# Attention scores on 64-row halves of the TensorE array

## The chip, the cores and the metric

The kernel runs on one core of one Trainium2 chip. The metric is the device time of one execution in microseconds; the kernel before took 2372.79 us as the median of 3 runs (2371.71 to 2375.66).

## What is computed

The input is 128 graphs of 64 nodes with 384 features, and a weighted adjacency of 64 by 64 for each graph. A transformer layer with 8 heads (head size 48) comes first, then a two-layer graph convolution, each followed by a residual sum and a layer norm. The change is in the first part of the first layer:

```
q = split_heads(x @ wq + bq)
k = split_heads(x @ wk + bk)
v = split_heads(x @ wv + bv)
scores = einsum('bhqd,bhkd->bhqk', q, k) * 48 ** -0.5 + adj
ctx = softmax(scores) @ v ; x1 = rmsnorm(x + ctx @ wo + bo)
x2 = rmsnorm(x1 + silu(x1 @ w1 + b1) @ w2 + b2) ; x = layernorm(x + x2)
...
```

## The kernel before

The 8192 tokens are cut into 32 steps of 256 tokens, that is two tiles t of 128 tokens (two graphs each). `attention_block` runs the transformer layer as a hand-written software pipeline: each engine has a `body(i, a, f, e, n)`, and in one turn of the loop step `a` goes through attention, step `f = a - 1` through the feed-forward part (FFN), step `e = a - 2` through the last norms, and step `n = a + 1` is loaded. `pipeline` (L84) calls two turns ahead of a hardware loop and three behind it. The order of work on each engine is the order in which `body` calls its helpers; the engines meet through semaphores (`Signal`) only. Then a second block does the graph convolution; the change does not touch it.

In a turn, TensorE (PE) does: the output projection of `f`; `queries` (three chunks of 128 query features, feature-major), `keys` (three chunks), `values` for tile 0; `transpose_x1` for `f`; `values` for tile 1; `scores(a, 0)` and `scores(a, 1)` (L387); and then twelve FFN chunks (`hidden_chunk`, with `down` three chunks later), between which stand the transposes of the probabilities, the `contexts` (probabilities times values, L417) and the transposes of the heads. Products of activations with weights use three passes in a rounded 32-bit format (hi and lo parts); scores and contexts are in plain f32, and each such product shows as two PE instructions.

The 384 query features lie in three chunks of 128 rows (partitions). A head has 48, so heads 2 and 5 lie across two chunks. `PIECES` lists the 10 pairs of head and chunk. ScalarE (ACT, `query_pieces` L517) and VectorE (DVE, `query_pieces` L659) make of each chunk one masked copy per piece, in which the rows of all other heads are zero. ACT does chunks 0 and 2 (6 copies), DVE chunk 1 (4 copies). A score product then contracts over all 128 rows of a piece and of the key chunk; it does one graph's 64 queries (the stationary operand) and 64 keys (the moving one), and its output lies in one half of the partitions for graph g of the tile:

```
mm = pe.matmul(work[lanes, 2 + t, h * NODES:(h + 1) * NODES], q_piece[:, j, tokens],
               kT[:, PIECES[j][1], tokens], start=(j == own[0]), stop=(j == own[-1]))
```

So a tile has 10 pieces by 2 graphs, 20 products. Tile t's scores go to PSUM bank 2 + t of `work`, in which `values` of the same tile stood before; so each `scores(a, t)` waits for `v_copied` of its tile, which `copy_values` (DVE, L668) gives when the values are in SBUF. DVE then scales the scores and adds the adjacency (`bias_scores`, L675), takes the row maximum and subtracts it, and ACT takes the exponential. DVE's order there is `copy_values(a, 0)`, `left_x1T(f)`, `copy_values(a, 1)`, `bias_scores(a, 0)`, the peak of tile 0, `bias_scores(a, 1)`, the shift of tile 0, the peak of tile 1, and then the FFN's `gate_chunk`. `left_x1T` (L719) takes the low part of the transposed x1, after ACT's `round_x1T` (L555), after PE's `transpose_x1`.

`contexts` already works on quarters of the array: its 16 products of a tile (32 PE instructions) contract over 64 rows (one graph's keys), go round the four quarters (row half s, column half g), have 50 moving columns, and write the two row halves to two different banks.

PSUM is full: `work` has four banks, `hidden` two, and `y` two, where `down` adds up the FFN's result over the twelve chunks. `add_down` reads `y` at the end of a turn and gives `y_added`.

Of the kernel before, what the change touches and what calls it, by code (L numbers as in the profile page):

```python
# [13 lines left out]
P = 128  # L14
# [23 lines left out]

PIECES = [(h, c) for c in range(KC) for h in range(HEADS) if h * DH < (c + 1) * P and (h + 1) * DH > c * P]
NPIECE = len(PIECES)  # L40
# [8 lines left out]

C_MASK, C_BQ, C_BK, C_B1 = 0, NPIECE, 2 * NPIECE, 2 * NPIECE + KC  # L50
C_COLS = C_B1 + FC
# [4 lines left out]
S_Q = 0  # L56
S_K = S_Q + NPIECE * STEP
S_PROB = S_K + KC * STEP
S_PROBT = S_PROB + TILES * HEADS * NODES
S_V = S_PROBT + TILES * HEADS * NODES  # L60
S_SWAP = S_V + TILES * HEADS * DV
# [40 lines left out]
def attention_block(nc, x, xT, adj, weights, cols, rows, ident, mid, scratch, next_weights, next_in):  # L102
# [3 lines left out]
    with ctx:  # L106
# [24 lines left out]

        q_piece = scratch[:, S_Q:S_K].rearrange("p (j n) -> p j n", n=STEP)
        kT = scratch[:, S_K:S_PROB].rearrange("p (k n) -> p k n", n=STEP)
        prob = scratch[:, S_PROB:S_PROBT].rearrange("p (t h n) -> p t h n", t=TILES, n=NODES)
        probT = scratch[:, S_PROBT:S_V].rearrange("p (t j n) -> p t j n", t=TILES, n=P)
        v = scratch[:, S_V:S_SWAP].rearrange("p (t h d) -> p t h d", t=TILES, d=DV)
# [182 lines left out]
        def _(pe):  # L319
# [66 lines left out]
            def scores(a, t):  # L386
                pe.wait_ge(v_copied.sem, v_copied.upto(a, t))  # L387
                if t == 0:
                    pe.wait_ge(k_copied.sem, k_copied.upto(a))
                    pe.wait_ge(q_act.sem, q_act.upto(a))  # L390
                    pe.wait_ge(q_dve.sem, q_dve.upto(a))
                for h in range(HEADS):
                    own = [j for j, (head, _) in enumerate(PIECES) if head == h]
                    for j in own:
                        for g in range(2):
                            lanes = slice(g * NODES, (g + 1) * NODES)
                            tokens = slice(t * P + g * NODES, t * P + (g + 1) * NODES)
                            mm = pe.matmul(work[lanes, 2 + t, h * NODES:(h + 1) * NODES], q_piece[:, j, tokens],
                                           kT[:, PIECES[j][1], tokens], start=(j == own[0]), stop=(j == own[-1]))
                mm.then_inc(s_ready.sem, 1)  # L400
# [59 lines left out]
            def body(i, a, f, e, n):  # L460
# [12 lines left out]
                for c in range(FC):  # L473
                    if f is not None:
                        hidden_chunk(f, c)
                        if c >= LAG:
                            down(f, c - LAG)
                    if a is not None:
# [11 lines left out]
                if f is not None:  # L490
                    for c in range(FC - LAG, FC):
                        down(f, c)

# [3 lines left out]
        def _(act):  # L497
# [6 lines left out]
            act.wait_ge(const_in, 32)  # L504
            act.wait_ge(consts, 5)

# [10 lines left out]
            def query_pieces(a, m):  # L517
                act.wait_ge(q_ready.sem, q_ready.upto(a, m))
                if m == 0:
                    act.wait_ge(s_ready.sem, s_ready.upto(a - 1))  # L520
                own = [j for j, (_, c) in enumerate(PIECES) if c == m]
                for j in own:
                    ins = act.activation(q_piece[:, j, :], work[:, m, 0:STEP], ACT.Identity,
                                         bias=col[:, C_BQ + j:C_BQ + j + 1], scale=col[:, C_MASK + j:C_MASK + j + 1])
                ins.then_inc(q_act.sem, 1)
# [101 lines left out]
        def _(dve):  # L627
            for s in (xT_left, q_dve, v_copied, s_biased, s_peak, s_shifted, c_share, c_scaled,
# [7 lines left out]

            dve.tensor_tensor(col[:, C_BQ:C_BQ + NPIECE], col[:, C_BQ:C_BQ + NPIECE], col[:, C_MASK:C_MASK + NPIECE],
                              ALU.mult).then_inc(consts, 1)
            dve.tensor_scalar(col[:, C_B1:C_B1 + FC], col[:, C_B1:C_B1 + FC], 0.5, None, ALU.mult)\
# [5 lines left out]
            dve.wait_ge(consts, 5)  # L645

# [12 lines left out]
            def query_pieces(a, m):  # L659
                dve.wait_ge(q_ready.sem, q_ready.upto(a, m))  # L660
                dve.wait_ge(s_ready.sem, s_ready.upto(a - 1))
                own = [j for j, (_, c) in enumerate(PIECES) if c == m]
                for j in own:
                    ins = dve.tensor_scalar(q_piece[:, j, :], work[:, m, 0:STEP], col[:, C_MASK + j:C_MASK + j + 1],
                                            col[:, C_BQ + j:C_BQ + j + 1], ALU.mult, ALU.add)
                ins.then_inc(q_dve.sem, 1)
# [777 lines left out]
def lay_out(inputs):  # L1444
# [7 lines left out]
    def columns(b):  # L1452
        return b.reshape(-1, P).T
# [3 lines left out]
    l1 = {k[7:]: a for k, a in v.items() if k.startswith("L1_gnn_")}  # L1457
    feature = [c * P + np.arange(P) for _, c in PIECES]
    piece_mask = np.stack([(f // DH == h) for (h, _), f in zip(PIECES, feature)], 1).astype(np.float32)
    node = np.arange(P)[:, None] % NODES  # L1460
# [6 lines left out]
        "adj": v["adj"].reshape(TOKENS, NODES),  # L1467
        "weights0": np.concatenate([chunks(w) for w in (l0["wq"], l0["wk"], l0["wv"][:, CTX_FEATURE],
                                                         l0["wo"][CTX_FEATURE], l0["w1"], l0["w2"])], 1),
        "cols0": np.concatenate([piece_mask, np.stack([l0["bq"][f] for f in feature], 1)]  # L1470
                                + [columns(l0["bk"]), columns(l0["b1"])], 1),
        "rows0": np.broadcast_to(np.stack([l0[b] for b in ("bo", "alpha1", "gamma1", "b2", "alpha2", "gamma2")]
# [22 lines left out]
```

## Time and profile before

| | us |
|---|---|
| median of 3 runs | 2372.79 (2371.71 to 2375.66) |
| the profiled execution | 2373.78 |
| its span | 2372.0 |
| PE busy, and weight loads | 2277.4 (96%), 2144.1 (90%) |
| DVE, ACT, POOL busy | 1556.8, 1163.4, 637.9 |
| mean granted TensorE clock | 0.981 of full |

Times are microseconds from the start of the span unless marked ns. In a timeline a row stands for a run of like instructions: its start, its length, the engine, the line, the operation, and how many; behind it, in brackets, how long the engine had been idle before and who released it. PE instructions overlap in the array, so a run's length is the distance between the starts of the first and last instruction plus the duration of the last. PEld is the loading of the stationary operand, which overlaps PE. "x80" for the two tiles of scores is 40 products in two instructions each.

### The profile page before, as it was taken

How to read it: one execution, taken by the hardware profiler on the slowest of the kernel's cores; microseconds unless marked ns; L12 is line 12 of the kernel's file. 1: busy time of each engine (PE TensorE's matmuls, PEld its weight loads, DVE VectorE, ACT ScalarE, POOL GpSimd, SP SyncE). 2: the span in 40 equal slices, each digit the busy share in tenths (PEclk: the TensorE clock that was granted, in tenths of full speed). 3: DMA queues.
4: the chain of work that ended last, by engine and by line, in shares of the span. 5: the costliest groups of instructions: out<-in, count | busy, mean ns of one | idle time of the engine just before them, and what ended most of it. 6: DMA issues, size and time to landing. Idle time of an engine off the chain costs nothing. (4 is left out here: it accounts for less than half of the span.)

```text
span 2372.0 us, 59668 instructions
## 1 busy us (share of the span) xinstructions
PE 2277.4 (96%) x20416; PEld 2144.1 (90%) x20416; DVE 1556.8 (66%) x3521; ACT 1163.4 (49%) x2812; POOL 637.9 (27%) x868
## 2 busy tenths in 40 slices
PE   5999999999999999999999997599999999999995
PEld 5999999999999999999999997588988888898894
DVE  5656656656656756756666664467777777777774
ACT  5555555555555555565565554333433333343342
POOL 0212211211211211211211211134444443444443
PEclk8999999999999999999999999799999999999997
DMA  5011111111111101101101102222322232232231
GB/s 182 24 33 31 35 32 31 35 32 31 35 32 32 35 26 37 35 24 39 35 24 39 34 20 74 74 66 77 89 80 75 78 94 75 74 94 76 75 86 56
DMA packets 118084, 127.83 MB, mean 54 GB/s; under 512 B 36128, under 2 KB 114336, under 8 KB 117792
## 3 DMA queue, kind: packets, MB, share of 16 engines
q1 hardware_dynamic: 118048, 127.37, 18.4%
q8 instruction: 20, 0.33, 0.1%
q14 instruction: 16, 0.13, 0.0%
HBM read 70.44 MB, written 25.17 MB: 40 GB/s over the span
## 5 line engine op out<-in xcount | busy, mean ns | idle before, releaser
L1107 PE MATMUL g_banks<-g_w_hi,g_hT_hi 128*128 128x384 f32 x1152 | 405.0, 352 | 12.3 <-issue 10.7
L730 DVE SCALAR_TENSOR_TENSOR gate<-tanh,half 128x256 f32<-128x256 f32 x384 | 163.5, 426 | 381.4 <-ACT tanh L566 377.5
L1107 PE MATMUL g_banks<-g_w_lo,g_hT_hi 128*128 128x384 f32 x1152 | 390.6, 339 | 0.0
L1107 PE MATMUL g_banks<-g_w_hi,g_hT_lo 128*128 128x384 f32 x1152 | 390.2, 339 | 0.0
L564 ACT ACTIVATE half<-hidden,col 128x256 f32<-128x256 f32 x384 | 182.6, 475 | 344.2 <-PE hidden L330 344.1
L330 PE MATMUL hidden<-x1T_hi,w_hi 128*128 128x256 f32 x1152 | 349.1, 303 | 2.1 <-DVE x1T_lo L722 2.1
L330 PE MATMUL hidden<-x1T_lo,w_hi 128*128 128x256 f32 x1152 | 324.9, 282 | 0.0
L330 PE MATMUL hidden<-x1T_hi,w_lo 128*128 128x256 f32 x1152 | 324.2, 281 | 0.0
L828 POOL TENSOR_SCALAR power<-power 128x2 f32<-128x2 f32 x64 | 14.1, 221 | 1085.2 <-ACT squares L552 1085.2
L456 PE MATMUL y<-w_hi,h_hi 128*128 128x384 f32 x768 | 262.2, 341 | 0.0
L456 PE MATMUL y<-w_hi,h_lo 128*128 128x384 f32 x768 | 259.5, 338 | 0.0
L456 PE MATMUL y<-w_lo,h_hi 128*128 128x384 f32 x768 | 259.1, 337 | 0.0
L1107 PEld LDWEIGHTS g_banks<-g_w_hi,g_hT_hi 128*128 128x128 f32 x1152 | 217.9, 189 | 15.6 <-issue 11.7
L330 PEld LDWEIGHTS hidden<-x1T_hi,w_hi 128*128 128x128 f32 x1152 | 217.3, 189 | 13.3 <-issue 2.5
L330 PEld LDWEIGHTS hidden<-x1T_lo,w_hi 128*128 128x128 f32 x1152 | 218.9, 190 | 0.0
L1107 PEld LDWEIGHTS g_banks<-g_w_lo,g_hT_hi 128*128 128x128 f32 x1152 | 218.4, 190 | 0.0
L1107 PEld LDWEIGHTS g_banks<-g_w_hi,g_hT_lo 128*128 128x128 f32 x1152 | 217.6, 189 | 0.0
L330 PEld LDWEIGHTS hidden<-x1T_hi,w_lo 128*128 128x128 f32 x1152 | 217.6, 189 | 0.0
L1309 DVE TENSOR_TENSOR g_side<-g_banks,g_row 128x384 f32<-128x384 f32 x256 | 142.3, 556 | 101.5 <-PE g_banks L1107 100.7
L566 ACT ACTIVATE tanh<-hidden,col 128x256 f32<-128x256 f32 x384 | 180.4, 470 | 0.0
L330 PE MATMUL work<-xT_hi,w_hi 128*128 128x256 f32 x576 | 160.3, 278 | 15.0 <-DVE xT_lo L656 15.0
L736 DVE TENSOR_TENSOR h_lo<-gate,h_hi 128x256 fp32r<-128x256 f32 x384 | 161.4, 420 | 4.7
(137 smaller groups left out, 5292.9 us busy)
## 6 DMA issues: line engine op xcount, KB each, us to landing
g_acc<-g_itself SPq DMA_DIRECT2D x256, 96.0 KB, 2.1
xT_in<-in_xT SPq DMA_DIRECT2D x32, 384.0 KB, 3.1
x_in<-in_x SPq DMA_DIRECT2D x32, 384.0 KB, 3.1
mid<-normed SPq DMA_DIRECT2D x32, 384.0 KB, 2.5
g_m_in<-mid SPq DMA_DIRECT2D x32, 384.0 KB, 3.3
g_m_res<-mid SPq DMA_DIRECT2D x32, 384.0 KB, 3.7
out<-g_result SPq DMA_DIRECT2D x32, 384.0 KB, 2.5
scratch<-scratch SPq DMA_DIRECT2D x128, 50.0 KB, 1.9
```

The source lines that it names most:

```text
L330: mm = pe.matmul(out, left[u](k), right[w](k), start=(n == 0), stop=(n == len(terms) - 1))
L456: mm = pe.matmul(y[:, t, 0:D], hh[:, c % DEPTH, t * P:(t + 1) * P], ww[:, W2 + c, :], start=(c == 0 and n == 0), stop=(c == FC - 1 and n = ...
L564: act.activation(half[:, c % 2, :], hidden[:, c % 2, 0:STEP], ACT.Identity, bias=col[:, C_B1 + c:C_B1 + c + 1], scale=0.5)
L566: act.activation(tanh[:, c % 2, :], hidden[:, c % 2, 0:STEP], ACT.Tanh, bias=col[:, C_B1 + c:C_B1 + c + 1], scale=0.5).then_inc(h_tanh.sem, 1)
L730: dve.scalar_tensor_tensor(out=gate[:, c % 2, :], in0=tanh[:, c % 2, :], scalar=1.0, in1=half[:, c % 2, :], op0=ALU.add, op1=ALU.mult).the ...
L736: dve.tensor_tensor(h_lo[:, c % DEPTH, :], gate[:, c % 2, :], h_hi[:, c % DEPTH, :].bitcast(F32), ALU.subtract)\
L828: pool.tensor_scalar(power[:, :], power[:, :], 1.0 / D, RMS_EPS, ALU.mult, ALU.add).then_inc(ready.sem, 1)
L1107: mm = pe.matmul(banks[:, 3 + n % 3, 0:D], x[:, k, t * P:(t + 1) * P], w[:, r + k, :], start=(q == 0), stop=(q == len(terms) - 1))
L1309: dve.tensor_tensor(dst, banks[:, 3 + n % 3, 0:D], row[:, R_BIAS + l * MATS + m, :], ALU.add)\
```

## The change

The query and key features are put into another order on the host (`QK_FEATURE`). Each chunk of 128 rows now holds two halves of 64: a half has one whole head in 48 rows, and 16 rows of a head that is spread over the three chunks. The lower halves carry heads 0 to 3, the upper ones heads 4 to 7. A head that lies whole takes one product of 48 rows in its half, and the spread one takes three of 64 rows, in which a masked copy of the queries is zero outside the 16 rows. A tile has 24 products instead of 20, and they go round the quarters of the array: row half r, column half g.

Query copies are now two per chunk (a plain scaled one and a masked one), 6 instead of 10: ACT 4 instead of 6, DVE 2 instead of 4. The scale of the scores goes into them, so that `bias_scores` is an addition only. The two row halves write to two banks: for tile 0 these are the two banks of `y`, for tile 1 banks 2 and 3 of `work`. `scores(a, 0)` now waits for `y_added` of step a - 2 and no longer for `v_copied`; `scores(a, 1)` waits for `v_copied` of both tiles; the first `down` of a turn waits for `s_biased` of tile 0; `contexts(a, 0)` waits for `s_biased` of tile 1. One constant more is worked out on DVE at the start (`consts` 6 instead of 5), and the place of `v` in `scratch` moves.

```diff
+ROWS_OF = HEADS // 2
+PART = HALF - DH
+QK_FEATURE = np.array([f for c in range(KC) for r in range(2)
+                       for f in [*range((r * ROWS_OF + c) * DH, (r * ROWS_OF + c + 1) * DH),
+                                 *range((r * ROWS_OF + KC) * DH + c * PART, (r * ROWS_OF + KC) * DH + (c + 1) * PART)]])
...
-        scored = work[:, 2:4, :].rearrange("p b (h n) -> p b h n", n=NODES)
+        scored = [b.rearrange("p b (h n) -> p b h n", n=NODES) for b in (y[:, :, 0:ROWS_OF * NODES],
+                                                                          work[:, 2:4, 0:ROWS_OF * NODES])]
...
             def scores(a, t):
-                pe.wait_ge(v_copied.sem, v_copied.upto(a, t))
                 if t == 0:
+                    pe.wait_ge(y_added.sem, y_added.upto(a - 2))
                     pe.wait_ge(k_copied.sem, k_copied.upto(a))
                     pe.wait_ge(q_act.sem, q_act.upto(a))
                     pe.wait_ge(q_dve.sem, q_dve.upto(a))
...
+                else:
+                    pe.wait_ge(v_copied.sem, v_copied.upto(a))
+                pe.sem_inc(passed_pe, 1)
+                for h in range(ROWS_OF):
+                    parts = [(0, h, DH)] if h < KC else [(1, c, HALF) for c in range(KC)]
+                    for n, (w, c, size) in enumerate(parts):
+                        for r in range(2):
+                            features = slice(r * HALF, r * HALF + size)
+                            for g in range(2):
+                                lanes = slice(g * NODES, (g + 1) * NODES)
+                                tokens = slice(t * P + g * NODES, t * P + (g + 1) * NODES)
+                                mm = pe.matmul(scored[t][lanes, r, h, :], q_piece[features, w, c, tokens],
+                                               kT[features, c, tokens], start=(n == 0), stop=(n == len(parts) - 1))
                 mm.then_inc(s_ready.sem, 1)
...
                 if t == 0:
-                    pe.wait_ge(s_biased.sem, s_biased.upto(a, 0))
+                    pe.wait_ge(s_biased.sem, s_biased.upto(a, 1))
...
-            def down(f, c):
+            def down(f, c, a):
...
                     pe.wait_ge(y_added.sem, y_added.upto(f - 1))
+                    if a is not None:
+                        pe.wait_ge(s_biased.sem, s_biased.upto(a, 0))
...
-                dve.scalar_tensor_tensor(out=prob[:, t, :, :], in0=scored[:, t, :, :], scalar=QK_SCALE,
-                                         in1=near[:, t, None, :].broadcast_to([P, HEADS, NODES]),
-                                         op0=ALU.mult, op1=ALU.add).then_inc(s_biased.sem, 1)
+                dve.tensor_tensor(prob[:, t, :, :].rearrange("p (b h) n -> p b h n", b=2), scored[t],
+                                  near[:, t, None, None, :].broadcast_to([P, 2, ROWS_OF, NODES]), ALU.add).then_inc(s_biased.sem, 1)
```

PE in the loop's turn, from the values of tile 1 to the first FFN chunk (`work`, `y` and `hidden` are PSUM; `scratch` holds query pieces and keys); the kernel before:

```order
L330 MATMUL work<-w_hi,xT_hi 128x384 [waits a_k_copied]
...
L398 MATMUL work<-scratch 64x64 [waits a_q_act,a_q_dve,a_k_copied,a_v_copied]
L398 MATMUL work<-scratch 64x64 x19
L398 MATMUL work<-scratch 64x64 [waits a_v_copied]
L398 MATMUL work<-scratch 64x64 x19
L442 REGISTER_ALU [waits a_w_left]
L444 ISA [waits a_x1T_left,a_x1T_rounded]
L330 MATMUL hidden<-x1T_hi,w_hi 128x256 [waits a_h_tanh]
```

and the same place now:

```order
L335 MATMUL work<-w_hi,xT_hi 128x384 [waits a_k_copied]
...
L393 ISA
L408 MATMUL y<-scratch 64x64 [waits a_q_dve,a_q_act,a_y_added,a_k_copied]
L408 MATMUL y<-scratch 64x64 x23
L408 MATMUL work<-scratch 64x64 [waits a_v_copied]
L408 MATMUL work<-scratch 64x64 x23
L452 REGISTER_ALU [waits a_w_left]
L454 ISA [waits a_x1T_left,a_x1T_rounded]
L335 MATMUL hidden<-x1T_hi,w_hi 128x256 [waits a_h_tanh]
```

Tile 0's scores no longer stand behind `v_copied` and go to `y`; the wait for both tiles' values stands between the two tiles, ahead of tile 1's 24 products and of the FFN.

DVE in the loop's turn, from the query copies to the bias of tile 0 (`res` holds x1); the kernel before:

```order
L664 TENSOR_SCALAR scratch<-work,col 128x256 [waits a_s_ready,a_q_ready]
L664 TENSOR_SCALAR scratch<-work,col 128x256 x3
L714 SCALAR_TENSOR_TENSOR res<-res,scale,row 128x384 [waits a_rms1]
...
L672 TENSOR_TENSOR scratch<-work,row 128x8x48 [waits a_row_in,a_c_ready,a_v_ready]
L721 ISA [waits a_x1T_rounded]
L722 TENSOR_TENSOR x1T_lo<-work,x1T_hi 128x768 [waits a_h_ready]
L669 REGISTER_ALU
L672 TENSOR_TENSOR scratch<-work,row 128x8x48 [waits a_row_in,a_c_ready,a_v_ready]
L677 ISA [waits a_s_ready]
L679 SCALAR_TENSOR_TENSOR scratch<-work,near 128x512 [waits a_pT_ready,a_near_loaded]
```

and now:

```order
L676 TENSOR_SCALAR scratch<-work,col 128x256 [waits a_s_ready,a_q_ready]
L678 TENSOR_SCALAR scratch<-work,col 128x256
L727 SCALAR_TENSOR_TENSOR res<-res,scale,row 128x384 [waits a_rms1]
...
L686 TENSOR_TENSOR scratch<-work,row 128x8x48 [waits a_row_in,a_c_ready,a_v_ready]
L734 ISA [waits a_x1T_rounded]
L735 TENSOR_TENSOR x1T_lo<-work,x1T_hi 128x768 [waits a_h_ready]
L683 REGISTER_ALU
L686 TENSOR_TENSOR scratch<-work,row 128x8x48 [waits a_row_in,a_c_ready,a_v_ready]
L691 ISA [waits a_s_ready]
L693 TENSOR_TENSOR scratch<-y,near 128x512 [waits a_pT_ready,a_near_loaded]
```

Two query copies are gone, and the bias of tile 0 reads `y`; the order is otherwise as it was, and the copy of tile 1's values still stands behind the low part of x1T.

## Rows read from the trace of the kernel before

**Rows 1.** The page: PE's busy time, then the 40 equal slices of the span.

```profile
PE 2277.4 (96%) x20416; PEld 2144.1 (90%) x20416; DVE 1556.8 (66%) x3521; ACT 1163.4 (49%) x2812; POOL 637.9 (27%) x868
PE   5999999999999999999999997599999999999995
PEclk8999999999999999999999999799999999999997
```

**Rows 2.** Busy times by window: from-to, length, PE, PEld, DVE, ACT, POOL, clock, DMA, GB/s.

```profile
65.06:1408.00 1342.94, 1342.92 (x13018) 1305.79 (x13016) 852.22 (x1801) 763.83 (x1887) 257.97 (x328) 1.00 0.11 32
```

**Rows 3.** Timeline of PE in one turn, around the scores and the first `down`.

```profile
331.16 0.34 PE L330 MATMUL work<-w_hi,xT_lo 128*128 128x384 f32 x1
331.43 2.55 PE L398 MATMUL work<-scratch 128*64 128x64 f32 x80
333.91 0.39 PE L330 MATMUL hidden<-x1T_hi,w_hi 128*128 128x256 f32 x1
...
338.60 0.42 PE L456 MATMUL y<-w_hi,h_hi 128*128 128x384 f32 x1
```

**Rows 4.** Timeline of PE in the same turn, around the contexts of tile 0.

```profile
344.68 0.34 PE L456 MATMUL y<-w_hi,h_lo 128*128 128x384 f32 x1
344.95 0.68 PE L429 MATMUL work<-scratch 64*64 64x50 f32 x32
345.56 0.39 PE L330 MATMUL hidden<-x1T_hi,w_hi 128*128 128x256 f32 x1
```

**Rows 5.** Lines L398 and L429: durations ns (least/median/most), first and last start.

```profile
L398 PE MATMUL work<-scratch x2560: 222/222/271, 26.0 to 1408.2; 128*64 128x64 f32 x197
L429 PE MATMUL work<-scratch x2048: 218/218/341, 36.1 to 1425.0; 64*64 64x50 f32 x187
```

**Rows 6.** Timeline of DVE in the same turn, from the low part of x1T on.

```profile
330.99 0.96 DVE L722 TENSOR_TENSOR x1T_lo<-work,x1T_hi 128x768 fp32r<-128x768 f32 x1
331.87 0.55 DVE L672 TENSOR_TENSOR scratch<-work,row 128x384 f32<-128x384 f32 x1
333.03 0.69 DVE L679 SCALAR_TENSOR_TENSOR scratch<-work,near 128x512 f32<-128x512 f32 x1 [0.62 <-PE work L398]
...
334.96 0.68 DVE L689 TENSOR_TENSOR scratch<-scratch,peak 128x512 f32<-128x512 f32 x1
...
336.39 0.43 DVE L730 SCALAR_TENSOR_TENSOR gate<-tanh,half 128x256 f32<-128x256 f32 x1 [0.15 <-ACT tanh L566]
...
337.90 0.42 DVE L736 TENSOR_TENSOR h_lo<-gate,h_hi 128x256 fp32r<-128x256 f32 x1
```

**Rows 7.** Timelines of the other copies: `y` read, query copies, rounding of x1T.

```profile
318.46 1.02 DVE L742 TENSOR_TENSOR res<-y,res 128x384 f32<-128x384 f32 x2 [1.97 <-PE y L456]
...
323.80 2.83 ACT L523 ACTIVATE scratch<-work,col 128x256 f32<-128x256 f32 x6
...
324.20 1.90 DVE L664 TENSOR_SCALAR scratch<-work,col 128x256 f32<-128x256 f32 x4
...
330.05 0.81 ACT L558 ACTIVATE x1T_hi<-work 128x768 fp32r<-128x768 f32 x1 [1.82 <-PE work L382]
```

**Rows 8.** Timeline of the first turn: a DVE result and the PE instruction that waits for it.

```profile
42.95 0.56 DVE L697 TENSOR_TENSOR heads_out<-work,share 128x384 f32<-128x384 f32 x1
...
43.56 0.50 PEld L436 LDWEIGHTS work<-idn,heads_out 128*128 128x128 f32 x3 [1.38 <-DVE heads_out L697]
```

**Rows 9.** Timeline of PE: the scores of the second and of the last step.

```profile
62.58 2.55 PE L398 MATMUL work<-scratch 128*64 128x64 f32 x80
...
1405.83 2.55 PE L398 MATMUL work<-scratch 128*64 128x64 f32 x80
```

**Rows 10.** Timeline of the first turn: the scores, their bias, a rounding of late weights.

```profile
26.04 2.55 PE L398 MATMUL work<-scratch 128*64 128x64 f32 x80
...
27.47 0.69 DVE L679 SCALAR_TENSOR_TENSOR scratch<-work,near 128x512 f32<-128x512 f32 x1 [0.77 <-PE work L398]
...
34.62 0.84 ACT L510 ACTIVATE w_hi<-res 128x768 fp32r<-128x768 f32 x1 [1.08 <-DMA res<-in_weights]
```

More of the change, by code:

```diff
@@ L36 @@
 CTX_EPS = 1e-12
-PIECES = [(h, c) for c in range(KC) for h in range(HEADS) if h * DH < (c + 1) * P and (h + 1) * DH > c * P]
-NPIECE = len(PIECES)
 HALF = P // 2
 PAIRS = HEADS // 2
+ROWS_OF = HEADS // 2
[3 more added lines that the diff above has]
+                                 *range((r * ROWS_OF + KC) * DH + c * PART, (r * ROWS_OF + KC) * DH + (c + 1) * PART)]])
 DV = DH + 2
@@ L48 @@
 WROWS = W2 + FC
-C_MASK, C_BQ, C_BK, C_B1 = 0, NPIECE, 2 * NPIECE, 2 * NPIECE + KC
+C_PART, C_BQ, C_BP, C_BK, C_B1 = 0, 1, 1 + KC, 1 + 2 * KC, 1 + 3 * KC
 C_COLS = C_B1 + FC
@@ L56 @@
 S_Q = 0
-S_K = S_Q + NPIECE * STEP
+S_K = S_Q + 2 * KC * STEP
 S_PROB = S_K + KC * STEP
 S_PROBT = S_PROB + TILES * HEADS * NODES
-S_V = S_PROBT + TILES * HEADS * NODES
+S_FREE = S_PROBT + TILES * HEADS * NODES
+S_V = max(S_FREE, W1 // 2 * 2 * D)
 S_SWAP = S_V + TILES * HEADS * DV
@@ L130, in attention_block @@
         near = sb("near", [P, TILES, NODES])
[L132 removed]
+        q_piece = scratch[:, S_Q:S_K].rearrange("p (w k n) -> p w k n", w=2, n=STEP)
         kT = scratch[:, S_K:S_PROB].rearrange("p (k n) -> p k n", n=STEP)
         prob = scratch[:, S_PROB:S_PROBT].rearrange("p (t h n) -> p t h n", t=TILES, n=NODES)
[L135 removed]
+        probT = scratch[:, S_PROBT:S_FREE].rearrange("p (t j n) -> p t j n", t=TILES, n=P)
         v = scratch[:, S_V:S_SWAP].rearrange("p (t h d) -> p t h d", t=TILES, d=DV)
@@ L391, in scores @@
                     pe.wait_ge(q_dve.sem, q_dve.upto(a))
[L392 to L399, printed above, removed]
+                else:
[11 more added lines that the diff above has]
+                                               kT[features, c, tokens], start=(n == 0), stop=(n == len(parts) - 1))
                 mm.then_inc(s_ready.sem, 1)
@@ L476, in body @@
                         if c >= LAG:
-                            down(f, c - LAG)
+                            down(f, c - LAG, a)
                     if a is not None:
@@ L491, in body @@
                     for c in range(FC - LAG, FC):
-                        down(f, c)
+                        down(f, c, a)
             pipeline(pe, body)
@@ L504, in _ @@
             act.wait_ge(const_in, 32)
-            act.wait_ge(consts, 5)
+            act.wait_ge(consts, 6)
             def round_late(m):
@@ L520, in query_pieces @@
                     act.wait_ge(s_ready.sem, s_ready.upto(a - 1))
[L521 to L524, printed above, removed]
+                act.activation(q_piece[:, 0, m, :], work[:, m, 0:STEP], ACT.Identity, bias=col[:, C_BQ + m:C_BQ + m + 1],
+                               scale=QK_SCALE)
+                ins = act.activation(q_piece[:, 1, m, :], work[:, m, 0:STEP], ACT.Identity,
+                                     bias=col[:, C_BP + m:C_BP + m + 1], scale=col[:, C_PART:C_PART + 1])
                 ins.then_inc(q_act.sem, 1)
@@ L635, in _ @@
             dve.wait_ge(const_in, 32)
-            dve.tensor_tensor(col[:, C_BQ:C_BQ + NPIECE], col[:, C_BQ:C_BQ + NPIECE], col[:, C_MASK:C_MASK + NPIECE],
+            dve.tensor_tensor(col[:, C_BP:C_BP + KC], col[:, C_BQ:C_BQ + KC], col[:, C_PART:C_PART + 1].broadcast_to([P, KC]),
                               ALU.mult).then_inc(consts, 1)
+            dve.wait_ge(consts, 4)
+            dve.tensor_scalar(col[:, C_BQ:C_BQ + KC], col[:, C_BQ:C_BQ + KC], QK_SCALE, None, ALU.mult).then_inc(consts, 1)
             dve.tensor_scalar(col[:, C_B1:C_B1 + FC], col[:, C_B1:C_B1 + FC], 0.5, None, ALU.mult)\
@@ L644, in _ @@
                                   ALU.subtract).then_inc(w_left, 1)
-            dve.wait_ge(consts, 5)
+            dve.wait_ge(consts, 6)
             def left_late(m):
@@ L661, in query_pieces @@
                 dve.wait_ge(s_ready.sem, s_ready.upto(a - 1))
[L662 to L665, printed above, removed]
+                dve.tensor_scalar(q_piece[:, 0, m, :], work[:, m, 0:STEP], QK_SCALE, col[:, C_BQ + m:C_BQ + m + 1],
+                                  ALU.mult, ALU.add)
+                ins = dve.tensor_scalar(q_piece[:, 1, m, :], work[:, m, 0:STEP], col[:, C_PART:C_PART + 1],
+                                        col[:, C_BP + m:C_BP + m + 1], ALU.mult, ALU.add)
                 ins.then_inc(q_dve.sem, 1)
@@ L1457, in lay_out @@
     l1 = {k[7:]: a for k, a in v.items() if k.startswith("L1_gnn_")}
-    feature = [c * P + np.arange(P) for _, c in PIECES]
-    piece_mask = np.stack([(f // DH == h) for (h, _), f in zip(PIECES, feature)], 1).astype(np.float32)
+    part = np.where(np.arange(P)[:, None] % HALF >= DH, QK_SCALE, 0.0).astype(np.float32)
+    zero = np.zeros((P, KC), np.float32)
     node = np.arange(P)[:, None] % NODES
@@ L1467, in lay_out @@
         "adj": v["adj"].reshape(TOKENS, NODES),
-        "weights0": np.concatenate([chunks(w) for w in (l0["wq"], l0["wk"], l0["wv"][:, CTX_FEATURE],
+        "weights0": np.concatenate([chunks(w) for w in (l0["wq"][:, QK_FEATURE], l0["wk"][:, QK_FEATURE], l0["wv"][:, CTX_FEATURE],
                                                          l0["wo"][CTX_FEATURE], l0["w1"], l0["w2"])], 1),
-        "cols0": np.concatenate([piece_mask, np.stack([l0["bq"][f] for f in feature], 1)]
-                                + [columns(l0["bk"]), columns(l0["b1"])], 1),
+        "cols0": np.concatenate([part, columns(l0["bq"][QK_FEATURE]), zero, columns(l0["bk"][QK_FEATURE]),
+                                 columns(l0["b1"])], 1),
         "rows0": np.broadcast_to(np.stack([l0[b] for b in ("bo", "alpha1", "gamma1", "b2", "alpha2", "gamma2")]
```

## The prediction

> **What bounds the kernel now.** I first read the page's totals and slices: PE is busy in 96% of the span, and from the second slice to the end of the attention block its digit is 9, at the full granted clock (2.4 GHz) [rows 1]. The window from the first FFN chunk to the last step's scores says it sharply: of 1342.94 us PE is busy for 1342.92, while DVE has 852 and ACT 764 [rows 2]. So in the turns of the loop nothing but PE's own order sets the time, and a microsecond that PE saves per turn is one that the turn saves, until a wait takes its place. Turns come every (1405.83 - 62.58) / 30 = 44.78 us [rows 9]. The second block is not touched.
>
> Next I looked at the scores in the timeline. The last value product starts at 331.16, the 80 score instructions start at 331.43, and the first FFN instruction at 333.91 [rows 3]: the scores cost the turn 2.48 us. The last one starts 0.222 us before the run's end [rows 5], at 333.76, so 79 steps take 2.33 us, **29.5 ns an instruction**, and 0.15 us later the FFN goes on.
>
> Then the nearest thing to the new scores, the contexts: also plain f32, also quarters of the array, in the same round of row and column halves, with two banks. Their 32 instructions run from 344.95 for 0.68 us, the last taking 0.218 [rows 4, 5]: (0.68 - 0.218) / 31 = **14.9 ns an instruction**, and the next product starts at 345.56, also 0.15 after the last start. Half of 29.5 is 14.75. The contexts stream 50 columns and the old scores 64, but both load 64 columns of weights; if the stream set the pace, the contexts would be at 29.5 / 2 x 50 / 64 = 11.5. So what paces both looks like the weight load, and it overlaps between row halves.
>
> **The change, part by part.**
>
> *Score instructions.* Per turn 2 tiles x 24 products x 2 instructions = 96 instead of 80. I take 14.9 ns each, the contexts' pace. Bounds: 14.9 x 64 / 50 = 19.1 ns if the stream does set it, and 14.75 below.
>
> *The wait for the values.* Before, tile 1's first score started at 331.43 + 40 x 0.0295 = 332.61; the copy of tile 1's values on DVE ends at 331.87 + 0.55 = 332.42 [rows 6], so the wait was hidden by tile 0's scores. Now tile 0 is through with its issue at 331.43 + 48 x 0.0149 = 332.15. PE follows a DVE result at 0.05 us: copy end 42.95 + 0.56 = 43.51, weight load 43.56 [rows 8]. Tile 1 so starts at 332.47, after a new stall of **0.32 us**. Behind it in PE's queue stands the whole FFN of the turn. Can the copy come earlier? It stands on DVE behind the low part of x1T (330.99 to 331.95), which follows ACT's rounding (330.05 to 330.86), which had waited 1.82 us for PE's own transposes [rows 6, 7]. All this hangs on PE's order, not on DVE's load, and the change does not move it.
>
> *Sum of a turn.* Tile 1 from 332.47, 47 x 0.0149 = 0.70 to its last start at 333.17, plus 0.15: the FFN starts at 333.32 instead of 333.91, **0.59 us** saved. At 19.1 ns it is 332.47 + 0.90 + 0.15 = 333.52, 0.39 saved. Steps 1 to 31 have this form: 31 x 0.59 = **18.3 us**, or 12.1 at the slow end.
>
> *Query copies.* ACT's six take 2.83 us, DVE's four 1.90 [rows 7], so about 0.94 and 0.95 go. I price this at nothing: PE does not wait for them (rows 2 leave it 0.02 us of idle time in 30 turns), being busy with the key and value products meanwhile. What follows on both engines, the rounding of x1T, waits for PE as shown. If PE's cover were gone it would be worth these 0.9 us; it is not.
>
> *Bias of tile 0.* One two-input addition over 512 elements in place of a scaled one; the subtraction of the peak, of the same size, takes 0.68 like the bias's 0.69 [rows 6]; nothing. It used to start 0.45 us after tile 0's last score start (331.43 + 39 x 0.0295 = 332.58; 333.03). Now that start is at 332.13, so the bias can start at 332.58, just behind the value copy. DVE's row of biases, peaks and shift thus moves up by 0.45 us and the FFN by 0.59. The first gate had 0.15 us of slack [rows 6], which just covers the 0.14. PE feels the gate only at `down`, at 338.60, with the low part ready at 338.32 [rows 3, 6]. Nothing, and 0.1 us a turn if the cover fails, 3 us in all.
>
> *Other new waits.* `y_added` is given by 319.48 [rows 7], 12 us before the scores. The first `down` waits for the bias of tile 0 (done by about 333.3), some five microseconds before; `contexts(a, 0)` for that of tile 1, over nine. Nothing. No DMA is added or moved past another; SP and POOL keep their order, and the swap of values hangs on the same value copy.
>
> *Start.* One 3-column operation more on DVE, where the shortest DVE row here, with 256 columns, takes 0.42 us [rows 6]. In the first turn the scores begin at 26.04 and DVE waits 0.77 us for them; the bias may start up to 0.4 us sooner, but that turn then waits for late weights by DMA, 1.08 us in one place [rows 10]. Between 0.4 gained and 0.4 lost; I take nothing.
>
> Sum: 18.3 us off the profiled execution's 2373.78, that is 2355.5. The median of the runs is 1.0 us under that execution, so I forecast **2354.5 us** (-0.8%).
>
> **The rivals.**
>
> 1. *The forecast's mechanism at a smaller gain.* The 19.1 ns pace leaves 12.1 us, and DVE's lost slack takes up to 3 more: 2361 to 2364. Against the pace: the comparison with 11.5 ns above.
>
> 2. *No wait appears,* because the value copy comes sooner than I think: 95 x 0.0149 + 0.15 = 1.57 us instead of 2.48, 0.91 a turn, 28 us, 2344. Against it: the chain PE, ACT, DVE ahead of the copy, without a gap on DVE from 330.99 to 332.42 [rows 6].
>
> 3. *The row halves do not overlap for these products, and it gets slower.* If the pace stays 29.5 ns an instruction, 96 take 95 x 0.0295 + 0.15 = 2.95 us, 0.47 more a turn: +14.7 us, 2387.5. The point that decides is the pace at which 95 steps fill the old 2.33 us: 24.5 ns. What could do it: three of a half's products accumulate into the same place one round apart, and weights of 48 and 64 rows alternate, neither of which the contexts do. Against it: the old scores also accumulated two pieces, one after the other, at an even pace.
>
> 4. *A floor per instruction near 24.5 ns,* so that more and smaller instructions bring nothing: 2373. The contexts' 14.9 ns speak against any such floor in this mode. The Trainium skill, "TensorE: Matmul & The Clock Gate", section "Back-to-back issue gap", gives matmuls of 1 to 64 columns about 60 cycles, some 25 ns, however small; an estimate by it is 95 x 25 ns + 0.15 = 2.53 us, no gain at all. The trace disagrees with it, the old scores standing just above that floor and the contexts well below.
>
> **How the numbers follow.** Forecast with its near sizes 0.72; rival 1, 0.10; rival 2, 0.06; rival 3, 0.07; rival 4 and other ends near no change, 0.05. A measurement of this kernel tells about 0.2% (4.7 us) from nothing. Faster is the forecast with rivals 1 and 2: 0.88; same 0.05; slower 0.07. The range leaves out rivals 2, 3 and 4 (0.18). It goes down to 2348: the forecast with a stall 0.1 us shorter than read (3.1), 0.4 from the first turn, and 2.9, as far as one run before stood above the median. It goes up to 2364, rival 1 with both of its losses.
>
> **What would show it.** Right: the score line has 96 PE instructions a turn on 64x64 quarters at 14 to 16 ns; PE gets a new row of waits, scores for the copy of the values on DVE, 31 times about 0.3 us; turns come every 44.2 us; the query copies fall to 4 and 2 a turn with no trace in the time. Wrong: an instruction pace above 19 ns; no such wait, or one much longer, in which case the copy has moved; PE waiting for gates or low parts of the FFN after the scores; or a pace by 30 ns and turns of more than 45 us.

## The result, and the profile after

The changed kernel takes 2357.32 us (median of 4 runs, 2355.7 to 2357.43) against 2372.6 of the kernel before on the same chip (2371.71 to 2375.66): a ratio of 0.9929, 95% interval 0.9917 to 0.9941. That is 15 us by the medians, where 18.3 had been forecast. The profiled execution took 2357.37, its span 2355.6.

The page's totals and slices have hardly moved against [rows 1]; PE's share is the same 96%:

```profile
PE 2255.4 (96%) x20928; PEld 2119.0 (90%) x20928; DVE 1553.3 (66%) x3458; ACT 1138.9 (48%) x2748; POOL 637.5 (27%) x868
```

The 512 PE instructions more are 16 in each of the 32 steps: four products more in each of two tiles, two instructions a product. What happened stands in PE's timeline of one turn, around the scores (to be held against [rows 3]):

```profile
327.32 0.34 PE L335 MATMUL work<-w_hi,xT_lo 128*128 128x384 f32 x1
327.59 0.93 PE L408 MATMUL y<-scratch 48*64 48x64 f32 x48
328.70 0.93 PE L408 MATMUL work<-scratch 48*64 48x64 f32 x48 [0.19 <-DVE scratch L686]
329.56 0.39 PE L335 MATMUL hidden<-x1T_hi,w_hi 128*128 128x256 f32 x1
...
334.11 0.33 PE L468 MATMUL y<-w_hi,h_hi 128*128 128x384 f32 x1
```

The 48 instructions of a tile run for 0.93 us, of which the last one's 0.218 are its own duration: (0.93 - 0.218) / 47 = 15.1 ns an instruction, against 29.5 before and 14.9 in the contexts [rows 4, 5]. Tile 0 could hand over at 327.59 + 48 x 0.0151 = 328.32; tile 1 starts at 328.70. The new stall is 0.38 us long. The bracket shows only 0.19 of it, because the profile counts PE as busy until the last instruction's modelled end. From the first score to the first FFN instruction it is 1.97 us instead of 2.48.

DVE in the same turn (against [rows 6]):

```profile
327.13 0.96 DVE L735 TENSOR_TENSOR x1T_lo<-work,x1T_hi 128x768 fp32r<-128x768 f32 x1 [0.40 <-ACT x1T_hi L570]
328.01 0.55 DVE L686 TENSOR_TENSOR scratch<-work,row 128x384 f32<-128x384 f32 x1
328.75 0.69 DVE L693 TENSOR_TENSOR scratch<-y,near 128x512 f32<-128x512 f32 x1 [0.20 <-PE y L408]
```

The copy of tile 1's values ends at 328.56 and PE goes on 0.14 us later. In the waits of PE from the second step to the end of the attention block, a view that names who released whom and gives total, count and longest, there is one new row:

```profile
PE work L408 <- DVE scratch L686: 5.5, 29, 0.2
```

Turns now come every 371.77 - 327.59 = 44.18 us by the first scores of two successive turns. The next table has every stage of a turn from PE's timeline, as the distance between the first instruction of one stage and that of the next, for the two kernels and those experiments that need it. "Queries, keys" are 54 products of 256 columns; "FFN" is everything from the first FFN chunk to the next turn's first output product, contexts and transposes included. Each row is one turn; the medians over the 27 or 28 steady turns of each profile lie within 0.03 us of it. Only in e8 do turns differ by more: 43.78 and 43.85 us alternate (28.62 and 28.69 in the FFN), with a mean of 43.82.

| us of a turn | output | queries, keys | values, x1T | scores | FFN | turn |
|---|---|---|---|---|---|---|
| before | 3.15 | 6.14 | 3.88 | 2.48 | 29.12 | 44.77 |
| changed | 3.14 | 6.42 | 3.91 | 1.97 | 28.75 | 44.19 |
| old addresses (e1) | 3.14 | 6.15 | 3.88 | 1.99 | 28.98 | 44.14 |
| before, shifted (e7) | 3.16 | 6.47 | 3.91 | 2.48 | 29.07 | 45.09 |
| banks exchanged (e2) | 3.14 | 6.41 | 5.02 | 1.57 | 28.77 | 44.91 |
| row half outside (e3) | 3.14 | 6.41 | 3.90 | 2.51 | 28.78 | 44.74 |
| values first (e4) | 3.14 | 6.41 | 3.91 | 1.77 | 28.84 | 44.07 |
| and shift later (e5) | 3.15 | 6.41 | 3.90 | 1.77 | 28.78 | 44.01 |
| copies as before (e6) | 3.15 | 6.41 | 3.91 | 1.97 | 28.83 | 44.27 |
| x1T moved (e8) | 3.14 | 6.15 | 3.88 | 1.99 | 28.63 | 43.79 |
| best (e9) | 3.14 | 6.15 | 3.88 | 1.77 | 28.68 | 43.62 |
| every product (e10) | 3.14 | 6.41 | 3.91 | 1.97 | 28.76 | 44.20 |
| before, x1T moved (e11) | 3.14 | 6.15 | 3.88 | 2.48 | 28.82 | 44.47 |

So the changed kernel saves 0.58 us a turn, very nearly the 0.59 that were forecast, but not where the forecast had them: the scores give 0.51, queries and keys cost 0.28 and the FFN gives 0.37, and neither of these two was in the prediction (values and x1T cost 0.03 more). The instructions of both are the same as before.

Over 31 turns that is 18.0 us. In the profiles, the second block's first PE instruction, after its wait for the loaded rows, comes 17.9 us sooner:

```profile
1497.53 1.52 PE L1069 MATMUL g_banks<-g_idn,g_m_in 128*128 128x128 f32 x6 [18.82 <-DMA g_m_in<-mid]
...
1505.81 0.66 PE L1107 MATMUL g_banks<-g_w_hi,g_hT_hi 128*128 128x384 f32 x1 [4.32 <-issue]
```

in the kernel before, and in the changed one:

```profile
1479.59 1.51 PE L1082 MATMUL g_banks<-g_idn,g_m_in 128*128 128x128 f32 x6 [19.42 <-DMA g_m_in<-mid]
...
1489.12 0.66 PE L1120 MATMUL g_banks<-g_w_hi,g_hT_hi 128*128 128x384 f32 x1 [5.57 <-issue]
```

That 18.0 and 17.9 agree so closely is chance: from the fifth turn on the mean saving is 0.56 us a turn, 17.3 over 31 turns, and most of the rest comes from three longer turns (44.97, 44.82 and 44.99 us) near the start of the kernel before. Of the 17.9, 1.25 us are gone again a few rows later, where PE stood for 5.57 us instead of 4.32 before its first large product with nothing in the profile to name as the cause. The change does not touch that place. With the old addresses (run e1 below) the same wait is 5.19 us, and it is 4.32 in e10, which differs from the changed kernel in nothing but the order of the score products. Why it differs is open.

### The profile page after: what moved, and what is told of

It reads as the page before. It is cut to its first block and busy times, and to the rows that moved or that the text cites. A ratio compares the mean times of both kernels' runs of the same rounds, so it can differ in the third digit from the quotient of the medians.

```text
span 2355.6 us, 60628 instructions
## 1 busy us (share of the span) xinstructions
PE 2255.4 (96%) x20928; PEld 2119.0 (90%) x20928; DVE 1553.3 (66%) x3458; ACT 1138.9 (48%) x2748; POOL 637.5 (27%) x868
```

## The experiments

**The wait for the values.** The banks of the two tiles are exchanged, so that tile 0 has to wait for the values.

```diff
-(y[:, :, 0:ROWS_OF * NODES], work[:, 2:4, 0:ROWS_OF * NODES])
+(work[:, 2:4, 0:ROWS_OF * NODES], y[:, :, 0:ROWS_OF * NODES])
 # scores, tile 0
-pe.wait_ge(y_added.sem, y_added.upto(a - 2))
+pe.wait_ge(v_copied.sem, v_copied.upto(a))
 # scores, tile 1
-pe.wait_ge(v_copied.sem, v_copied.upto(a))
+pe.wait_ge(y_added.sem, y_added.upto(a - 2))
 # down, first chunk
-pe.wait_ge(s_biased.sem, s_biased.upto(a, 0))
+pe.wait_ge(s_biased.sem, s_biased.upto(a, 1))
```

> The changed kernel with the two tiles' PSUM banks exchanged: tile 0's scores go to work and wait for the copies of both tiles' values, tile 1's go to y. Theory, the value copy on DVE is what releases the scores: tile 0 starts about 1.1 us after the last value product instead of 0.27, PE stands still for about 0.9 us there, and a turn takes about 0.72 us more than 44.20, that is 44.9 and 2379 us in all, no better than before. Rival, the wait for the values is minor and the gain comes from the halves alone: 44.2 to 44.4 us a turn, 2357 to 2363.

It took 2379.93 us, the kernel before 2372.86 on that chip, and a turn 44.91 us. PE's timeline:

```profile
332.56 0.34 PE L335 MATMUL work<-w_hi,xT_lo 128*128 128x384 f32 x1
333.93 0.93 PE L408 MATMUL work<-scratch 48*64 48x64 f32 x48 [1.04 <-DVE scratch L686]
334.65 0.92 PE L408 MATMUL y<-scratch 48*64 48x64 f32 x48
335.50 0.39 PE L335 MATMUL hidden<-x1T_hi,w_hi 128*128 128x256 f32 x1
```

The scores alone are at their shortest here, 1.57 us for 96 instructions, and start 1.37 us after the last value product instead of 0.27 (1.1 had been expected; the cost of the turn came out as expected). All that the halves gain is lost in one wait, and this one run is 7 us longer than the kernel before. The place of the first scores in the FFN's banks is thus worth 0.72 us a turn, more than the whole gain of the change.

**Alternating row halves.** The loop over the row half is put outside the loop over the heads.

```diff
-for h in range(ROWS_OF):
-    for n, (w, c, size) in enumerate(parts):
-        for r in range(2):
+for r in range(2):
+    for h in range(ROWS_OF):
+        for n, (w, c, size) in enumerate(parts):
```

> The changed kernel with the same 24 products of a tile in another order: all of the lower row half, then all of the upper one, instead of in turn. Theory, instructions of two row halves overlap only when they alternate: the pace goes from 14.9 to about 29.5 ns an instruction, the scores of a turn take about 2.95 us instead of 1.97, the wait for the values vanishes behind tile 0, and all of it takes about 30 us more, 2387. Rival, the pace comes from the smaller products themselves (64 rows or fewer): 14.9 ns stays, 2357.

2373.03 us (one time), a turn of 44.74. The first theory is right in the pace and wrong in the time. The last 17 instructions of the second tile's upper half run with nothing beside them:

```profile
333.16 0.69 PE L408 MATMUL work<-scratch 48*64 48x64 f32 x17
333.78 0.38 PE L335 MATMUL hidden<-x1T_hi,w_hi 128*128 128x256 f32 x1
```

The last of them takes 0.218 of this itself: (0.69 - 0.218) / 16 = 29.5 ns an instruction, as for the products of 128 rows in the kernel before. The rival is out: products of 48 and 64 rows are no faster by themselves (the column halves take turns in all three kernels). What brings 29.5 to 15.1 is the alternation of the row halves.

That the scores nevertheless take 2.51 us and not 2.95 lies in the places where one half follows the other. There the next half starts while the last instructions of the one before it are still running, as at the seam of the two tiles:

```profile
331.27 1.32 PE L408 MATMUL y<-scratch 48*64 48x64 f32 x44
332.40 0.27 PE L408 MATMUL work<-scratch 48*64 48x64 f32 x2
332.43 0.23 PE L408 MATMUL y<-scratch 64*64 64x64 f32 x2
```

The four halves of a turn start at 331.27, 331.80, 332.40 and 332.93, that is 0.53 to 0.60 us apart, where 24 instructions at 29.5 ns would take 0.71. Three such seams bring the mean over the 95 steps to 24.8 ns. With 96 instead of 80 instructions the overlap at the seams eats itself up (2.51 against 2.48 us), so in this kernel all of the gain is the overlap of the two row halves. The wait for the values did not vanish, as the theory had it: tile 1 starts 0.14 us after the copy's end at 332.26, as in the changed kernel.

The Trainium skill says of small products, in "TensorE: Matmul & The Clock Gate", section "The mechanism", that a weight load overlaps with running products only if it is in another row group. The paces of the scores agree with it: 29.5 ns in one row half, 15.1 in two. That it is the load, and not another part of the instruction, that overlaps is not shown by any run here, and the trace does not bear out the "only" for larger products: with PE busy for 96% of the span and PEld for 90%, most loads for 128 rows run beside a product on the same rows. The floor of about 25 ns that the prediction cited from the Trainium skill shows at neither place: 29.5 lies above it, 15.1 below.

**A finer alternation.** The row half changes at every product instead of every second one (the loop over the graphs g outside the loop over r).

> The changed kernel with the row half changing at every product (lower, upper, lower, upper) instead of at every second one. If only alternation counts, the pace stays 14.9 to 15.1 ns an instruction and a turn 44.2 us, 2357. If the column halves must follow one another within a row half for two loads to overlap, the pace goes up, by as much as to the 24.8 ns seen without alternation: 0.1 to 0.5 us a turn, 2360 to 2373.

2354.13 us (one time), scores of 1.97 us, a turn of 44.20. That the two halves take turns counts; how finely does not, between one and two. (The 24.8 ns in this expectation is the mean of the run before, seams included.)

**The same instructions at other places in memory.** The changed kernel has 22 constant columns where there were 35. These are 52 bytes of a partition, and with the alignment all buffers that are allocated behind them lie 64 bytes lower. Run e1 gives the columns back, unused.

```diff
-C_COLS = C_B1 + FC
+PAD = 13
+C_COLS = C_B1 + FC + PAD
...
-                                 columns(l0["b1"])], 1),
+                                 columns(l0["b1"]), np.zeros((P, PAD), np.float32)], 1),
```

> The changed kernel with 13 unused columns behind its constants, so that every buffer behind them lies where it lay before the change (64 bytes further on); nothing else differs. Between the two profiles the query and key products went from 6.15 to 6.41 us a turn, and FFN chunks 0 to 3 with the first down from 5.81 to 5.59, though their instructions are the same. Theory A, the addresses do it: queries and keys back to 6.15 us, chunks 0 to 3 with the first down back to about 5.8, turns of about 44.26 us instead of 44.20. Theory B, the work of the other engines beside them does it: both stay as in the changed kernel, 6.41 and 5.59, turns of 44.20 us.

2354.61 us (2353.54 to 2355.72, 4 runs; the ratio to before is 0.9922, 0.9906 to 0.9939). The queries' first product and the values' first product, in the changed kernel:

```profile
361.45 0.28 PE L335 MATMUL work<-xT_hi,w_hi 128*128 128x256 f32 x1
...
367.86 0.33 PE L335 MATMUL work<-w_hi,xT_hi 128*128 128x384 f32 x1
```

and with the old addresses:

```profile
360.75 0.28 PE L336 MATMUL work<-xT_hi,w_hi 128*128 128x256 f32 x1
...
366.89 0.33 PE L336 MATMUL work<-w_hi,xT_hi 128*128 128x384 f32 x1
```

6.41 us against 6.14 for 54 products, 118.7 ns each against 113.7: theory A, the addresses, holds for queries and keys. In the FFN it holds in part: of the 0.37 us that the FFN had gained, 0.23 go with the addresses and 0.14 stay. The turn of 44.14 is neither theory's. The two effects of the shift nearly cancel, which is why the changed kernel's total looked as forecast.

The 0.14 that stay are two waits of PE in the kernel before, which are all but gone with the change. They show in the loads of the stationary operand (PEld), which come every 0.12 us around them. At the start of the fourth FFN chunk and at the first `down` they come 0.22 and 0.21 us behind the load ahead, in the kernel before:

```profile
337.20 0.19 PEld L330 LDWEIGHTS hidden<-x1T_hi,w_lo 128*128 128x128 f32 x1
337.42 0.19 PEld L330 LDWEIGHTS hidden<-x1T_hi,w_hi 128*128 128x128 f32 x1
...
338.36 0.19 PEld L330 LDWEIGHTS hidden<-x1T_hi,w_lo 128*128 128x128 f32 x1
338.57 0.19 PEld L456 LDWEIGHTS y<-w_hi,h_hi 128*128 128x128 f32 x1
```

and 0.15 and 0.12 us behind it with the change at the same addresses (e1):

```profile
331.91 0.19 PEld L336 LDWEIGHTS hidden<-x1T_hi,w_lo 128*128 128x128 f32 x1
332.06 0.19 PEld L336 LDWEIGHTS hidden<-x1T_hi,w_hi 128*128 128x128 f32 x1
...
333.01 0.19 PEld L336 LDWEIGHTS hidden<-x1T_hi,w_lo 128*128 128x128 f32 x1
333.13 0.19 PEld L469 LDWEIGHTS y<-w_hi,h_hi 128*128 128x128 f32 x1
```

The fourth chunk writes to the bank of `hidden` that the second one had, and so waits until ACT has taken the tanh of that: its load comes 0.05 us after the tanh's end (337.37 in the kernel before). The first `down`'s comes 0.25 us after the end of DVE's low part (338.32) in the kernel before and in both of its variants below, e7 and e11. The products follow: the step behind the first product takes 0.214 instead of 0.129 us in the fourth chunk, and 0.257 instead of 0.178 at the first `down` (medians of 28 turns), together 0.16.

**The same shift on the kernel before** (16 more unused columns):

> The kernel before with 16 unused columns behind its constants, so that the buffers behind them lie 64 bytes further on; nothing else differs. Theory A (addresses): queries and keys slow down from 6.15 to about 6.41 us a turn and FFN chunks 0 to 3 with the first down speed up from 5.81 to about 5.59, if 64 bytes on does what 64 bytes back did. Theory B (the other engines' work): both stay, turns of 44.78 us.

2382.7 us (one time), 9.8 slower than the kernel before on that chip (2372.86). Queries and keys went to 6.47 us as theory A has it. The FFN did not follow it, with 29.07 against 29.12, and 5.79 instead of the expected 5.59 for chunks 0 to 3 with the first `down`: 64 bytes up is not in every stage what 64 bytes down is.

**One buffer's place.** Run e8 is the run with the old addresses and a gap ahead of x1T, the moving operand of the FFN's first products:

```diff
+        unused = sb("unused", [P, 24])
         x1T_hi = sb("x1T_hi", [P, KC, STEP], F32R)
```

> The changed kernel with the 13 unused columns (old addresses) and 96 unused bytes ahead of x1T, so that x1T lies 64 bytes past a multiple of 128 as xT does in the kernel before; nothing else differs from the run with the old addresses. Theory, products of 256 columns run at 114 ns when the moving buffer lies so, and at 117 to 120 elsewhere: an FFN chunk of nine takes 1.02 us instead of 1.05 to 1.08, a turn 0.3 to 0.6 us less than 44.14, 2337 to 2346. Rival, what counted for the queries and keys is another buffer's place (the weights' distance, the copies' targets): turns stay at 44.1 us, 2354.

2345.12 us (2344.64 to 2345.32, 4 runs; ratio 0.9877, 0.986 to 0.9893), a turn of 43.82 in the mean, 0.30 less than without the gap (44.12). The size is the lower end of what I expected, and the theory's 114 ns come in one part of the FFN only: the steps within its second chunk are 113.5 ns in the mean (119.9 in e1), those within its eighth, tenth and twelfth 117.3 (119.7 to 119.9). So the place counts, but not by the rule I had in mind. Since the FFN's later buffers move along with x1T, which of them matters was not separated.

**The same gap in the kernel before:**

> The kernel before with 96 unused bytes ahead of x1T, nothing else. If the place of x1T counts by itself, as between the two runs of the changed kernel that differ in it (0.35 us a turn): turns of 44.4 us, 2361 to 2363. If the gain needs the changed kernel: 44.77 us, 2372.

2364.8 us (2362.73 to 2366.82, 4 runs; ratio 0.9961, 0.9946 to 0.9976), a turn of 44.47 us, 0.30 less, as in e8 and a little less than expected, with the FFN at 28.82 instead of 29.12. A gap of 96 bytes that no instruction reads or writes makes the old kernel 9 us faster, over half of what the whole change brings.

**The order on DVE.** The copy of tile 1's values goes ahead of the low part of x1T:

```diff
                 if a is not None:
                     copy_values(a, 0)
+                    copy_values(a, 1)
                 if f is not None:
                     left_x1T(f)
                 if a is not None:
-                    copy_values(a, 1)
                     bias_scores(a, 0)
```

> The changed kernel with one exchange on DVE: the copy of tile 1's values ahead of the low part of x1T. The first theory, the wait for the value copy is the price: tile 1's scores start about 0.29 us sooner. What then comes late is the FFN: the low part of x1T and the whole row of biases, peaks and gates on DVE end about 0.35 us later, the first down waits for its low part, and a turn takes 44.1 to 44.4 us, no gain, 2354 to 2363. Rival, DVE has slack enough: turns of 43.9 us, 2348.

2353.06 us (one time), a turn of 44.07: 0.12 better, between the two theories. PE's timeline:

```profile
326.18 0.93 PE L408 MATMUL y<-scratch 48*64 48x64 f32 x48
326.99 0.93 PE L408 MATMUL work<-scratch 48*64 48x64 f32 x48
327.95 0.38 PE L335 MATMUL hidden<-x1T_hi,w_hi 128*128 128x256 f32 x1
...
332.52 0.42 PE L468 MATMUL y<-w_hi,h_hi 128*128 128x384 f32 x1
335.16 0.34 PE L468 MATMUL y<-w_hi,h_hi 128*128 128x384 f32 x1
```

Tile 1 now follows tile 0 after 0.81 us instead of 1.11, so 0.30 of the stall is gone. Of this, 0.10 comes back at the next instruction: the FFN starts 0.96 after tile 1 instead of 0.86, since the low part of x1T is now the later one. Another 0.09 comes back at the first `down`, which takes 1.14 us up to the transposes behind it instead of 1.05: the same wait for DVE's low part as in the kernel before. In the next run tile 1's subtraction of the peak (`softmax_shift(a, 1)`) moves from FFN chunk 0 to chunk 1.

> As the exchange of values and x1T on DVE, and the subtraction of tile 1's peak one FFN chunk later, behind the second gate and the first low part instead of ahead of them. If what comes late in the exchange alone is that row on DVE, the first down no longer waits: 0.2 to 0.3 us a turn less than the changed kernel, 43.9 to 44.0, 2348 to 2351. If the FFN's own start is what waits (for the low part of x1T), no gain over the exchange alone.

2349.88 us (one time), a turn of 44.01. The first `down` is back at 1.05, the FFN's later start stays. The price of the wait is thus seen in both directions: exchanging the banks makes 1.10 us of it (1.37 - 0.27) instead of 0.38 and costs the difference, 0.72; this order takes 0.30 off.

**The query copies.** Two extra masked copies a turn on ACT and two on DVE, into an unused part of `scratch`, make it as many as before.

> The changed kernel with as many query copies as before: two extra ones a turn on ACT and two on DVE, into an unused place. The first theory, the fewer copies bring nothing: turns of 44.20 us within 0.03, 2357. On DVE the first scaling of x1, which takes 2.18 us in the changed kernel and 1.32 before, goes back to about 1.3, so that x1 is done at the same time in both. Rival, the copies carry part of the gain: turns of 44.3 us or more, 2360 and up.

2356.14 us in its one time, a turn of 44.27, 0.08 more: between the two theories, and nearer to nothing. The whole time does not show it, because the second block took 1.9 us less in this run. The whole 0.08 is in the FFN's first chunks, and it is the first of the two waits above: ACT's tanh of the second chunk ends 3.41 us after the FFN's start instead of 3.33, and the step behind the fourth chunk's first product takes 0.188 us instead of 0.118 (medians of 28 turns). Why ACT comes later there was not found. DVE's first scaling of x1 takes 1.38 us here:

```profile
320.98 1.38 DVE L733 SCALAR_TENSOR_TENSOR res<-res,scale,row 128x384 f32<-128x384 f32 x1
```

In the changed kernel, and POOL at the same time:

```profile
365.17 2.18 DVE L727 SCALAR_TENSOR_TENSOR res<-res,scale,row 128x384 f32<-128x384 f32 x1
...
367.86 0.61 DVE L727 SCALAR_TENSOR_TENSOR res<-res,scale,row 128x384 f32<-128x384 f32 x1
...
365.10 1.84 POOL L867 TENSOR_TENSOR x_gamma<-x_in,row 128x768 f32<-128x768 f32 x1
```

and in the kernel before:

```profile
370.77 1.32 DVE L714 SCALAR_TENSOR_TENSOR res<-res,scale,row 128x384 f32<-128x384 f32 x1
...
369.83 1.84 POOL L854 TENSOR_TENSOR x_gamma<-x_in,row 128x768 f32<-128x768 f32 x1
```

The same operation on the other 384 columns, when POOL is idle, takes 0.61 us. It ends 0.41 us after POOL in the changed kernel (367.35, 366.94) and 0.42 after it in the kernel before (372.09, 371.67), though it starts 0.07 us after POOL in one and 0.94 in the other. Most of the microsecond that DVE saves on copies is spent waiting for POOL.

**Both gains together**, the places of e8 and the order of e5:

> The changed kernel with the 13 unused columns, the 96 bytes ahead of x1T, the copy of tile 1's values ahead of the low part of x1T, and the later subtraction of tile 1's peak. If the places in memory (0.35 to 0.40 us a turn) and the order on DVE (0.18) add up: turns of 43.6 us, 2339 to 2341. If they share a wait: 43.8 us, 2345.

2335.66 us (2335.13 to 2336.99, 5 runs; before 2373.97; ratio 0.9839, 0.9826 to 0.9853), a turn of 43.62. They add up, with the turn as expected and the time 3 us under the expected range: 1.6% instead of 0.7%. This version beats both kernels.

## Why the prediction held, and where it did not

*The pace.* 14.9 ns was taken from the contexts, 15.1 was measured. The argument that the moving columns do not set it was right, and so was the upper bound's rejection. Rival 3 had the pace of products that do not take turns, 29.5 ns (e3); its time, 2387.5, does not follow even then, since the halves overlap where they meet, and e3 took the 2373 of rival 4. Rival 4's floor itself is out: 15.1 ns lies below it.

*The wait.* Forecast 0.32 us, measured 0.38; the copy ended where it should, but PE followed it after 0.14 us, not the 0.05 that the sum took from the first turn's transposes. The term "scores of a turn" was therefore 0.51 saved, not 0.59. Over 31 turns this alone is 15.8 us. Rival 2, no wait, is out by the 0.38 us in PE's timeline and by both directions in which the wait was moved.

*The query copies.* "I price this at nothing" was wrong by 0.08 us a turn at most. The time saved on DVE was gone before it could reach anyone, at POOL. What reached PE came by ACT, whose tanh of the second FFN chunk ends sooner with fewer copies, so that the fourth chunk no longer waits for it (e6).

*The first `down`.* The prediction read 0.28 us of slack there, from the low part's end at 338.32 to the first product at 338.60, and took nothing. There was none: the stationary operand is loaded ahead of the product, and in the kernel before this load came late. The 0.42 us of that first product in [rows 3], where other products of `down` take 0.33 or 0.34, is this wait. That it is gone gives another 0.08 us a turn. Nor do the 0.02 us of idle time in 30 turns [rows 2] mean that PE waits for nothing: PE counts as busy until a product's modelled end, and both waits, 0.16 us a turn, lie within that.

*What the prediction did not have at all.* The change makes a table of constants 52 bytes shorter, and the prediction priced the move of everything behind it at nothing without naming it. It costs 0.27 us in queries and keys (6.42 - 6.15) and gives 0.23 in the FFN. Another 0.14 in the FFN come with the change and not with the addresses: the two waits just named. The turn of 44.19 hit the forecast's 44.19 (44.78 - 0.59) because these terms and the mis-sized wait cancel: -0.51 in place of -0.59, +0.28, +0.03 in the values, -0.37. The mechanism at the scores was right; that the turn was met this closely is luck.

*Chances and range.* 2357.3 lies in the range, 2.8 us above the forecast. Of this, 1.25 us are the longer wait in the second block, 0.95 the median, which was put 1.0 us under the profiled execution and came out 0.05 under it, 0.4 the loop with its start (17.9 instead of 18.3), and the rest the end of the second block.

## What to carry to other kernels

Small products gained here when consecutive ones used different row halves of the array, and only then; halving the rows without taking turns left the pace at 29.5 ns. When a stage gets faster, look for the wait that its length had hidden, and place the buffers so that the first half of the stage needs nothing that is late: that choice was worth 0.72 us a turn, more than the net gain. Where two versions differ in the size of any buffer, compare the pace of instructions that did not change before crediting the edit. And where PE shows as busy throughout, look at the distance from one load of its stationary operand to the next: short waits for other engines show there.

## What was not expected of the hardware

TensorE's pace depends on where its operands lie in SBUF, down to shifts of 64 bytes: 54 products of 256 columns took 6.14 us or 6.41 (113.7 or 118.7 ns each) at the same granted clock of 1.00, with all buffers behind a table 64 bytes up or down. A gap of 96 bytes ahead of one buffer changed the time of the whole kernel by 9 us in two different kernels. Which operand's place matters, and by what rule, is open.

DVE's two-input operation of 0.61 us is held up beside POOL's of 1.84: started 0.07 us after it, it took 2.18 us, and it ended 0.4 us after POOL in each of the two kernels.

Plain f32 products of 48 and 64 rows inside one row half, with the column halves in turn, went at 29.5 ns an instruction (e3), exactly as products of 128 rows; with the row halves in turn as well they went at 15.1.
